# Attention scores from 64-row stacks, two heads side by side, with K stacked by three interleaving transfers

**Profile.** The page is one execution under the profiler, slowest core; times in us unless marked ns, Lnnn a source line. Parts: engine busy times, 40 slices in busy tenths (PEclk is TensorE's granted clock), DMA queues, the critical chain, the costliest instruction groups (busy, mean ns, idle before and its releaser), DMA issues.

```text
span 422.9 us, 14008 instructions
## 1 busy us (share of the span) xinstructions
PE 394.8 (93%) x5419; PEld 366.0 (87%) x5419; DVE 293.2 (69%) x393; ACT 270.8 (64%) x354; POOL 341.4 (81%) x248
## 2 busy tenths in 40 slices
PE   6799999999998999999999999999799999849977
PEld 5699998899997999999899999889799999727966
DVE  4976899987985769667786679756368955124763
ACT  3867585576676686767675766676576766714731
POOL 9239999999999999999999999999899999800010
PEclk9999999999999999999999999999899999997989
DMA  7556857846746647648566567467776662790000
GB/s 183 176 149 174 229 174 193 261 117 193 213 116 195 192 136 209 199 126 209 156 171 206 150 178 204 122 203 174 142 186 158 170 203 68 185 375 6 2 0 12
DMA packets 46208, 68.87 MB, mean 163 GB/s; under 512 B 9393, under 2 KB 35681, under 8 KB 43121
## 3 DMA queue, kind: packets, MB, share of 16 engines
q1 hardware_dynamic: 42832, 46.56, 41.7%
q0 software_dynamic: 3360, 22.11, 17.0%
HBM read 42.79 MB, written 0.13 MB: 101 GB/s over the span
## 4 chain that ended last, share of the span: by engine, by line
PE 58%; DMA 14%; SPq 10%; issue 6%; DVE 6%; ACT 5%; ACTq 0%; DVEq 0%
PE scores L429 18%; PE acc L445 14%; PE v_ps L415 10%; SPq L292 10%; PE k_ps L398 9%; DMA k_stack<-k_hi 7%; DMA raw<-ctx_dram 6%; ACT probs L710 4%; DVE probs L1060 1%; PE acc L475 1%; PE k_ps L687 1%; PE k_ps L672 1%; PE acc L505 1%; PE scores L681 1%; DVE k_stack L881 1%
## 5 line engine op out<-in xcount | busy, mean ns | idle before, releaser
L710 ACT ACTIVATE probs<-scores 128x1024 f32<-128x1024 f32 x196 | 190.1, 1026 | 58.9 <-PE scores L429 58.6
L881 DVE TENSOR_TENSOR k_stack<-k_ps,k_hi 32x512 fp32r<-32x512 f32 x196 | 134.8, 688 | 55.1 <-PE scores L429 52.7
L429 PE MATMUL scores<-q_stack,k_stack 128*128 128x256 f32 x784 | 120.3, 293 | 9.0 <-ACT probs L710 4.8
L429 PEld LDWEIGHTS scores<-q_stack,k_stack 128*128 128x128 f32 x784 | 101.8, 191 | 23.3 <-issue 11.2
L1228 POOL TENSOR_TENSOR prod<-down_y,stage_w 128x1024 f32<-128x1024 f32 x40 | 97.3, 2455 | 2.3 <-DMA stage_w<-down_w_dram 1.3
L874 DVE TENSOR_TENSOR c_lo<-raw,c_hi 128x512 fp32r<-128x512 f32 x49 | 90.5, 1847 | 12.2 <-ACT c_hi L707 12.1
L1228 POOL TENSOR_TENSOR prod<-up_y,stage_w 128x1024 f32<-128x1024 f32 x40 | 97.2, 2452 | 0.9
L445 PE MATMUL acc<-probs,v_sb 128*32 128x128 f32 x3136 | 95.8, 274 | 0.0
L445 PEld LDWEIGHTS acc<-probs,v_sb 128*32 128x32 f32 x3136 | 82.6, 110 | 6.8
L707 ACT ACTIVATE c_hi<-raw 128x512 fp32r<-128x512 f32 x49 | 31.0, 632 | 52.4 <-DMA raw<-ctx_dram 51.7
L1233 POOL TENSOR_TENSOR up_y<-prod 128x512 f32<-128x512 f32 x40 | 54.0, 1371 | 1.6
(11 more groups left out here) (159 smaller groups left out, 329.5 us busy)
## 6 DMA issues: line engine op xcount, KB each, us to landing
k_stack<-k_hi SPq DMA_DIRECT2D x392, 64.0 KB, 2.4
raw<-ctx_dram SPq DMA_DIRECT2D x49, 256.0 KB, 2.9
stage_w<-up_w_dram POOLq DMA_DIRECT2D x10, 1024.0 KB, 6.6
stage_w<-down_w_dram POOLq DMA_DIRECT2D x10, 1024.0 KB, 6.2
up_y<-w_exp_dram SPq DMA_DIRECT2D x2, 512.0 KB, 5.7
down_y<-w_con_dram POOLq DMA_DIRECT2D x2, 512.0 KB, 6.0
in_w<-in_w_dram SPq DMA_DIRECT2D x1, 1024.0 KB, 6.9
dt_w<-dt_w_dram SPq DMA_DIRECT2D x1, 1024.0 KB, 7.6
```

The costliest lines, as they stand in the source:

```text
L429: last = pe.matmul(scores[i % 2][:, j * 2 * NQ:(j + 1) * 2 * NQ], k_stack[par][:, g, j, t * TK:(t + 1) * TK], q_stack[:, g, j, :, :], star ...
L710: return act.activation(probs[i][:, :, :].rearrange("p h q -> p (h q)"), scores[i % 2][:, :], ACT.Exp, scale=DH ** -0.5)
L881: last = dve.tensor_tensor(k_stack[par][64:96, :, j, :], k_ps[par][pair, :, :], k_hi[par][pair, :, :], ALU.subtract)
```

**Old kernel.**

| what | value |
|---|---|
| time, median of 3 (lowest, highest) | 423.89 us (419.76, 428.19) |
| profiled execution: time, span | 424.74 us, 422.9 us |
| mean granted TensorE clock | 0.984 |
| PE, PEld, DVE, ACT, POOL busy | 394.8, 366.0, 293.2, 270.8, 341.4 us |
| PE busy from 120 to 200 us | 78.49 of 80 us, 1180 matmuls (104 a chunk), clock 1.00, DMA share 0.64 |
| scoring matmuls, L429 | x784, mean 293 ns, 256 columns |
| weighting matmuls, L445 | x3136, mean 274 ns, 128 columns |
| exponentials, L710 (ACT) | x196, mean 1026 ns, four a chunk |
| high part of context (L707) and of K (L696), ACT | mean 632 ns, 598 ns |
| low part of K, L881 (DVE) | x196, mean 688 ns, four a chunk |
| low part of context, L874 (DVE) | x49, mean 1847 ns |
| V with its bias, L892 (DVE) | x49, mean 692 ns |
| k_stack<-k_hi transfers | x392, 64 KB each, 2.4 us from issue to landing |
| raw<-ctx_dram transfers | x49, 256 KB each, 2.9 us |

**Reference program.**

```python
# x: 1 x 128 x 256, ctx: 1 x 12544 x 256
q, k, v = heads(layernorm(x) @ Wq.T + bq), heads(ctx @ Wk.T + bk), heads(ctx @ Wv.T + bv)
x = x + merge(softmax(q @ k.T / sqrt(16)) @ v) @ Wo.T + bo
x = x + mixer(layernorm(x))        # in_proj, conv of 4 taps, dt/B/C, scan over tokens, gate, out_proj
h = butterfly(layernorm(x) @ W_exp + b_exp, up_weights)
x = x + butterfly(gelu(h + up_bias), down_weights) @ W_con + b_con + down_bias
```

**Change tried.** Each head now has 64 rows of its own. A tile of q_T or K holds its 128 rows in the order (i, j): row 4i + j is row i of pair j, and the host permutes the columns of Wq and Wk to that order. Row 4i + n of the stack is part n of row i of a pair: n = 0 the high part, 1 the low part, 2 the high part again, 3 ones in K and shift and bias in q. So rows 0 to 63 belong to one head of the pair and rows 64 to 127 to the other, and each of them is scored by its own matmul of 128 columns; the two write different banks. K and q are stacked by three transfers each, K's low part among them: VectorE subtracts once into a new tile k_lo, and SyncE copies it. The first maxima are taken from the stacked scores. The order of work moves as well: V is projected for the next chunk, ahead of K for the one after it; the weighting of a chunk's second half is done in the next chunk's step; six buffers hold probabilities instead of four (two of them in the space of wq, wk and wv); ScalarE splits the context of the chunk three ahead between its exponentials. GpSimd sets the whole stacks at the start in place of their last rows.

```diff
+PARTS = 4
 STACK = 3
-K_COPIES = 2 * GP
+            def copy_k(part, rows, par, copied):
+                sp.dma_start(k_stack[par][rows:P:PARTS, :, :, :].rearrange("i j g n -> i j (g n)").bitcast(F32),
+                             part[par][:, :, :].rearrange("p g n -> p (g n)").bitcast(F32)).then_inc(copied, 16)
             def copy_k_hi(par, copied):
-                for r in range(2):
-                    for j in range(GP):
-                        sp.dma_start(k_stack[par][32 * r:32 * r + 32, :, j, :].bitcast(F32),
-                                     k_hi[par][32 * j:32 * j + 32, :, :].bitcast(F32)).then_inc(copied, 16)
+                copy_k(k_hi, 0, par, copied)
+                copy_k(k_hi, 2, par, copied)
+            def copy_k_lo(par, copied):
+                copy_k(k_lo, 1, par, copied)
             def stack_k(k):
                 sp.wait_ge(k_hi_done, k.c + 1)
                 wait_from(sp, scored, 4 * k.c - 4, k, 2)
                 copy_k_hi(k.par, stacked[k.par])
+                sp.wait_ge(k_lo_done, k.c + 1)
+                copy_k_lo(k.par, stacked[k.par])
...
                 t, g = i // 2, i % 2
                 for j in range(GP):
-                    last = pe.matmul(scores[i % 2][:, j * 2 * NQ:(j + 1) * 2 * NQ],
-                                     k_stack[par][:, g, j, t * TK:(t + 1) * TK],
-                                     q_stack[:, g, j, :, :], start=True, stop=True)
+                    for s in range(2):
+                        last = pe.matmul(scores[i % 2][:, 512 * s + j * NQ:512 * s + (j + 1) * NQ],
+                                         k_stack[par][SIDE[s], j, g, t * TK:(t + 1) * TK],
+                                         q_stack[SIDE[s], j, g, :], start=True, stop=True)
...
             def step(k):
...
                     score(k, i)
+                if k.has(1):
+                    project_v(k.later(1))
                 if k.has(2):
                     project_k(k.later(2))
                 for i in (2, 3):
                     pe.wait_ge(exped, 4 * k.c + i - 1)
                     score(k, i)
-                if k.has(2):
-                    project_v(k.later(2))
+                if k.number != 0:
+                    weigh_half(k.later(-1), 1)
                 pe.wait_ge(v_ready, k.c + 1)
-                for i in range(4):
+                weigh_half(k, 0)
+            def weigh_half(k, t):
+                for i in (2 * t, 2 * t + 1):
                     pe.wait_ge(exped, 4 * k.c + i + 1)
                     weigh(k, i, begin=(k.number == 0 and i == 0))
...
                 for i in range(4):
                     act.wait_ge(scored, 4 * k.c + i + 1)
-                    if k.number != 0:
+                    if k.number != 0 and i < 2:
                         act.wait_ge(weighed, 4 * k.c + i - 3)
-                    exp_scores(i).then_inc(exped, 1)
-                    if i == 0 and k.number == 0:
-                        high_context(k.later(3))
-                    if i == 1 and k.has(2):
-                        k_high(k.later(2))
-                if k.has(4):
-                    high_context(k.later(4))
+                    exp_scores(k.par, i).then_inc(exped, 1)
+                    if i == 1:
+                        if k.has(3):
+                            high_context(k.later(3))
+                        if k.has(2):
+                            k_high(k.later(2))
...
             def rest_of_k(par):
-                for j in range(GP):
-                    pair = slice(32 * j, 32 * j + 32)
-                    last = dve.tensor_tensor(k_stack[par][64:96, :, j, :], k_ps[par][pair, :, :],
-                                             k_hi[par][pair, :, :], ALU.subtract)
-                return last
+                return dve.tensor_tensor(k_lo[par][:, :, :], k_ps[par][:, :, :], k_hi[par][:, :, :], ALU.subtract)
             def k_low(k):
                 dve.wait_ge(k_hi_done, k.c + 1)
-                wait_from(dve, scored, 4 * k.c - 4, k, 2)
+                wait_from(dve, stacked[k.par], 16 * STACK * (k.nth - 1), k, 2)
...
             def step(k):
+                if k.has(3):
+                    lower_context(k.later(3))
                 if k.has(1):
                     v_out(k.later(1))
-                if k.has(3):
-                    lower_context(k.later(3))
                 if k.has(2):
                     k_low(k.later(2))
...
             for t in k_stack:
+                flat = t[:, :, :, :].rearrange("p j g n -> p (j g n)")
+                pool.memset(flat.bitcast(F32), 1.0).then_inc(stacks_set, 1)
...
-            pool.wait_ge(q_ready, 2)
-            for j in range(Q_ON_POOL):
-                pool.tensor_copy(q_stack[64:96, :, j, :, :], q_hi[32 * j:32 * j + 32, :, :, :]
-                                 ).then_inc(q_stacked_pool, 1)
-            pool.wait_ge(shift_in, 16 * ONES)
-            pool.wait_ge(stacked[1], 16 * K_COPIES)
+            pool.wait_ge(shift_in, 16 * Q_PARTS)
+            pool.wait_ge(stacked[1], 16 * STACK)
```

More of the change, by code:

```diff
@@ L38 @@
 VW = 32
+PARTS = 4
 STACK = 3
-K_COPIES = 2 * GP
-ONE_ROW = 32 * STACK
-ONES = 3
+SHIFT_ROW, BIAS_HI_ROW, BIAS_LO_ROW = (PARTS * n + STACK for n in range(3))
 INNER = 512
@@ L78, in perceiver_block @@
         var, std, rstd, newton = (sb(n, [P, 1]) for n in ("var", "std", "rstd", "newton"))
-        wq = sb("wq", [P, DC, D])
-        wk = sb("wk", [P, DC, D])
-        wv = sb("wv", [P, DC, D])
+        wq_wk = sb("wq_wk", [P, 2, DC, D])
+        wv_acc = sb("wv_acc", [P, 2, DC, D])
+        wq, wk, wv = wq_wk[:, 0, :, :], wq_wk[:, 1, :, :], wv_acc[:, 0, :, :]
         wo = sb("wo", [P, DC, D])
@@ L91, in perceiver_block @@
         q_T = sb("q_T", [P, 2, NQ])
-        q_hi = sb("q_hi", [P, 2, 2, NQ], F32R)
-        q_lo = sb("q_lo", [P, 2, 2, NQ], F32R)
-        q_stack = sb("q_stack", [P, 2, GP, 2, NQ], F32R)
+        q_hi = sb("q_hi", [P, 2, NQ], F32R)
+        q_lo = sb("q_lo", [P, 2, NQ], F32R)
+        q_stack = sb("q_stack", [P, GP, 2, NQ], F32R)
         raw = [sb(f"raw{i}", [P, DC, CK]) for i in range(2)]
@@ L98, in perceiver_block @@
         k_hi = [sb(f"k_hi{i}", [P, 2, CK], F32R) for i in range(2)]
-        k_stack = [sb(f"k_stack{i}", [P, 2, GP, CK], F32R) for i in range(2)]
+        k_lo = [sb(f"k_lo{i}", [P, 2, CK], F32R) for i in range(2)]
+        k_stack = [sb(f"k_stack{i}", [P, GP, 2, CK], F32R) for i in range(2)]
         v_sb = [sb(f"v_sb{i}", [P, CT, H, VW]) for i in range(2)]
         probs = [sb(f"probs{i}", [P, 8, NQ]) for i in range(4)]
+        late_probs = [t[:, :, :, :].rearrange("p a k n -> p (a k n)").rearrange("p (h q) -> p h q", q=NQ)
+                      for t in (wq_wk, wv_acc)]
         mx = sb("mx", [P, H])
@@ L166, in perceiver_block @@
         mixer_w_in = sem("mixer_w_in")
-        x_in, ident_in, side_in, wq_in, wk_in, wv_in, wo_in, mixer_in, ffn_in = (sem(n) for n in (
-            "x_in", "ident_in", "side_in", "wq_in", "wk_in", "wv_in", "wo_in", "mixer_in", "ffn_in"))
+        x_in, ident_in, wq_in, wk_in, wv_in, wo_in, mixer_in, ffn_in = (sem(n) for n in (
+            "x_in", "ident_in", "wq_in", "wk_in", "wv_in", "wo_in", "mixer_in", "ffn_in"))
         raw_in = [sem("raw_in0"), sem("raw_in1")]
@@ L180, in perceiver_block @@
         var_ready, std_ready = sem("var_ready"), sem("std_ready")
-        q_done, q_ready = sem("q_done"), sem("q_ready")
-        q_stacked_act, q_stacked_pool = sem("q_stacked_act"), sem("q_stacked_pool")
+        q_done = sem("q_done")
+        q_hi_ready, q_lo_ready, q_stacked, bias_in = (sem(n) for n in (
+            "q_hi_ready", "q_lo_ready", "q_stacked", "bias_in"))
+        stacks_set = sem("stacks_set")
         max_scored, max_read, max_turned, shift_ready, shift_in = (sem(n) for n in (
@@ L213, in perceiver_block, with probs_of @@
         dve_step, act_step = sem("dve_step"), sem("act_step")
+        def probs_of(par, i):
+            return late_probs[i - 2] if par and i >= 2 else probs[i]
         def row_on_all(name):
@@ L230, in perceiver_block, with stack_q, stack_heads @@
         h_ps = [scores[0][:, 0:256], scores[0][:, 512:768], scores[1][:, 512:768], v_ps[:, 0, :]]
+        LAST = NCH - 1
+        SIDE = [slice(P // 2 * s, P // 2 * (s + 1)) for s in range(2)]
+        def stack_q(eng, part, rows):
+            return eng.dma_start(q_stack[rows:P:PARTS, :, :, :].rearrange("i j g n -> i j (g n)").bitcast(F32),
+                                 part[:, :, :].rearrange("p g n -> p (g n)").bitcast(F32))
+        def stack_heads(eng, row, heads, landed):
+            return eng.dma_start(q_stack[row:P:P // 2, :, :, :].rearrange("s j g n -> s (j g) n").bitcast(F32),
+                                 heads[:, :].bitcast(F32))
+        Q_PARTS = 1
         block = ctx.enter_context(nc.Block())
-        LAST = NCH - 1
         class Chunk:
@@ L322, in _ @@
                 sp.dma_start(up_y[i][:, :], A["w_exp"][i]).then_inc(up_in, 16)
+            sp.wait_ge(stacks_set, 2)
```

(132 more changed lines are left out.)

42 lines of the change are left out of this document (18 added, 24 removed).

**Effect.** Change in run time: +1.2%.

The changed kernel takes 427.95 us (median of 4, 424.95 to 428.59), the kernel before 424.5 us in the same set of runs (4 runs): ratio 1.0125, 95% interval 1.0072 to 1.0178. The ratios and their intervals compare fast executions alone, so that they are not the quotients of the medians. The kernel is a little slower, by far less than 2%; a gain of 4% had been forecast. The profiled execution took 428.4 us, its span is 426.6 us, its mean granted clock 0.972 (0.984 before).

A forecast was written before the change was run, and what follows sets the result against it. TensorE was taken to bound attention; faster scoring would save 35 to 50 us, but GpSimd, ending at 361.5 us, would limit the gain to 19 us, less 1 to 3 us for a lower clock: about 406 us, range 400 to 415.

The forecast's parts named there:

- TensorE bounds attention, and scoring is on its path: In attention, five TensorE blocks fill a 6.85 us chunk; ScalarE needs 5.4 us and VectorE about 5.3.
- 32 matmuls of 64 rows take 1.0 to 1.4 us a chunk in place of 2.11: In attention's scoring, paired half-row matmuls shorten the chunk to 6.0 to 6.3 us, by 35 to 50 us in all.
- VectorE's four subtractions become one, and waits for exponentials vanish: In each chunk, four low-part writes (4 x 0.69 us) become one of about 0.69; later second-half weighting hides exponential waits.
- GpSimd takes over as the limit at 361.5 us: Behind attention, GpSimd's butterflies end at 361.5 us; TensorE's transposes of their result start about 362, limiting the gain to 19 us.
- The rival, K stacking that lands late: In each chunk, 768 KB instead of 512 lands late: chunk about 7.4 us, kernel about 440 us; slower given 0.09.
- The last sum: At the kernel's end, a span of 404 to 406 us was turned into a time of about 406 us.

**Why the prediction was wrong.**

The prediction said 406 us (400 to 415); 427.95 us were measured. The main cause is that TensorE did not get faster where it bounds the kernel: a pair of 64-row matmuls, side by side, takes 111 ns, and the one 128-row matmul that it replaces took 118. Scoring therefore takes 2.08 us a chunk in place of 2.11, and V's projection behind it takes 1.63 us in place of 1.44.

- **TensorE bounds attention, and scoring is on its path**: right. A steady chunk was 6.85 us of TensorE work before, and is 7.01 us after.
- **32 matmuls of 64 rows take 1.0 to 1.4 us a chunk in place of 2.11**: this step failed. It was sized from sixteen 32-row matmuls, 0.69 us in all, as if each cost 43 ns. The kernel before shows that they run four at a time (the timeline of their loads, cut off after 0.1 and 0.2 us):

```profile
13.73 0.22 PEld L544 LDWEIGHTS scores<-k_hi,q_hi 32*128 32x128 f32 x4 [0.21 <-issue]
13.73 0.33 PEld L544 LDWEIGHTS scores<-k_hi,q_hi 32*128 32x128 f32 x8 [0.21 <-issue]
```

  Four loads start within 0.04 us, the next four 0.11 us later. Tiles of 64 rows run only two at a time, at the same 0.11 us, so that each costs twice what a 32-row one does: sixteen pairs at 111 ns are 1.78 us of the 2.08 measured, before any change of the array's form.

  With half the streamed columns the pairs stayed 111 ns apart (426.9 us in all), with twice as many they were 117 ns apart (435.0 us): the halves do run side by side. A matmul of all 128 rows that streams 128 columns follows the next after 111 ns too. So neither the rows of the tile nor 64 or 128 streamed columns set the pace, but a fixed time for each load and its matmul in the same rows. Whether all of it is the load, which lasts 0.19 us in the records and overlaps its neighbours, no run separates.

  The Trainium skill, TensorE: Matmul & The Clock Gate, Part 2 ("Step-by-step"), says that the time of a load scales with its columns and that the row count does not matter; the traces agree on the rows: the median load of 128 columns lasts 186 ns for 32 rows, 188 for 64 and 189 for 128. A load of 128 rows and 32 columns lasts 110 ns, so that the load does grow with its columns, though less than in proportion.
- **Nothing was counted for changes of the array's form**: before, two blocks a chunk followed such a change, after four, 0.2 us each. Streaming 128 columns in place of 256 saves 0.22 us a chunk (0.11 for each scoring block, seen with full-row matmuls), the two more changes cost 0.39. With the full-row matmul of 256 columns put back into the new order of work the chunk came to 6.83 us and the kernel to a ratio of 1.0046 (1.0010 to 1.0083).
- **VectorE's four subtractions become one, and waits for exponentials vanish**: right, with 91 us of VectorE work gone and the time beyond steady chunks down from 10.7 to 5.0 us. In the two profiles that is worth 5.7 us, and 49 chunks longer by 0.16 us took 7.8.
- **GpSimd takes over as the limit at 361.5 us**: never reached. Its last addition began at 358.2 us, while attention ended at 375.1 and the transposes of its result began here:

```profile
384.55 1.97 PE k_ps L650 x8
```

- **The rival, K stacking that lands late**: did not come true. The transfers landed in 2.4 us, and TensorE waited for none between 40 and 340 us, although 768 KB a chunk are moved.
- **The start was left out.** q's parts, the biases and the shift now travel by transfers, among two 512 KB loads of w_exp, weights that are only needed later. The transfer of q's low part took 6.45 us (3.0 us with the two loads moved behind the stacking), TensorE stood idle for 3.3 us, its granted clock was 0.66 from 20 to 30 us (the lower level, 1.2 GHz, for most of it), and sixteen warm-up matmuls took 3.8 us in place of 1.8. Attention began 2.6 us later. With these loads held back until the shift had landed the ratio was 1.0001 (0.9950 to 1.0052), against 1.0125 (1.0072 to 1.0178): moving these two loads alone brought the time back, though the changed kernel was not timed again beside it. How it does so is shown only in part: in the one execution that was traced, the slowest of ten, attention began 2.0 us earlier. Holding the loads back only behind the stacking left the ratio at 1.0138 (1.0047 to 1.0230), since the shift's transfer then took 4.54 us.
- **The last sum** is short by a little: a span of 404 to 406 us is a time of 406 to 408, as the time was 1.8 us above the span. This is small beside the miss of 22 us.

So the change gains nothing where it was to gain, 0.03 us of scoring a chunk, and pays for it with 0.19 us in V. One point stays open. The changed kernel loses 6.8 us from 56.7 to 98.5 us: five chunks take 41.8 us, where five steady ones take 35.1. A subtraction on VectorE beside GpSimd takes up to 5.5 us there, V's copy comes behind it, and TensorE waits for that copy (us in total, times, longest, from 40 to 340 us):

```profile
PE v_ps L440 <- DVE v_sb L914: 4.5, 6, 1.5
```

Behind waits of 1.2 and 1.5 us its granted clock fell to the lower level twice; it is 0.83 from 60 to 70 us, where the kernel before had 1.00. Whether VectorE's new order of work (context first, then V) does this, or the later start, was not tried; with the loads of w_exp held back the traced execution still shows it, with 4.8 us of such waits.

**What to carry to other kernels.**

Before a matmul is split over rows so that halves run side by side, find out what sets its pace. Take the distance from one group of tiles that start together to the next, not the mean duration of a matmul and not the average over all starts: tiles that run four at a time look four times as cheap as they are in their own rows (here four in 0.11 us), and a tile of twice the rows has half as many neighbours. Here 111 ns for a load and its matmul did not shrink with the rows, nor with fewer than 128 streamed columns; with 256 it was 117 to 118 ns, so that more streamed columns for each load are what comes nearly free. Count the changes of tile form in a loop, 0.2 us each here, and look at what every transfer of the prologue queues with.

**What the runs showed of the hardware.**

- A 32-bit weight load of 128 columns with its matmul came every 111 ns at the full clock for 128 rows, and every 111 ns for a pair of 64-row tiles that start together. It was the same with 64 and with 128 streamed columns, and 117 to 118 ns with 256. Four 32-row tiles started together every 0.11 us.
- Two 64-row tiles do run side by side: a pair with 256 columns each every 117 ns, where one 128-row matmul of 256 columns needs 118 ns.
- Each change between 128-row, 64-row and 32-column tiles cost about 0.2 us: a scoring block took 1.15 us behind one and 0.95 without, V's block 1.63 and 1.44.
- VectorE's subtraction of two SBUF operands (128x512) took 0.69 us alone and up to 5.5 us beside GpSimd, longer than two of GpSimd's 2.4 us multiplications; the subtraction that reads PSUM took 0.68 us on average. One that ran beside GpSimd:

```profile
57.65 5.11 DVE L900 TENSOR_TENSOR c_lo<-raw,c_hi 128x512 fp32r<-128x512 f32 x1 [2.97 <-ACT c_hi L736]
```
